# Float32 projections as direct matmuls in place of three products of high and low parts

## The edit

The three projections take the float32 operands as they are: each (half, chunk) is one float32 matmul instead of three on fp32r parts. With that go the parts of the context (GpSimd `context_parts`, two operations a batch), of the normed input (`xnT_high` on ScalarE, `xnT_low` on GpSimd) and of the weights (`weight_high`, `weight_low`). The raw weights get a tile of their own. `Q` moves from stage 3 to stage 2, `V` from stage 0 to stage 2, the second norm's statistics from -2 to -1; the banks of the short tasks and the order within a turn are new on all engines.

```diff
-        xnT = sb("xnT", [P, 2, KC, S], F32R)
-        xnT_full = sb("xnT_full", [P, KC, S])
-        cT = sb("cT", [P, RING, 2, KC, S], F32R)
+        xnT = sb("xnT", [P, KC, S])
...
+        w_raw = sb("w_raw", [P, 3, KC, D])
...
-        w_raw = weT[:, 0:4]
...
-        BANK = {"MTb": 1, "V": 0, "R": 2, "XT": 1, "K": 0, "L": 2, "MTa": 1,
-                "O": 0, "X2T": 1, "Q": 2}
+        BANK = {"Q": 0, "R": 1, "MTb": 2, "V": 0, "K": 2, "L": 0, "MTa": 1,
+                "O": 2, "XT": 0, "X2T": 1}
...
-        STAGE = {"MTb": 0, "V": 0, "R": -3, "XT": 3, "K": 3, "L": -3, "MTa": 1,
-                 "O": -1, "X2T": -2, "Q": 3}
+        STAGE = {"Q": 2, "R": -3, "MTb": 0, "V": 2, "K": 3, "L": -3, "MTa": 1,
+                 "O": -1, "XT": 3, "X2T": -2}
...
-                        g.tensor_copy(cT[:, s, 0], c_sb[:, s]).then_inc(c_chain, 1)
...
-                        g.tensor_tensor(cT[:, s, 1], c_sb[:, s], cT[:, s, 0].bitcast(F32), ALU.subtract).then_inc(c_chain, 1)
...
-                        g.tensor_tensor(xnT[:, 1], xnT_full[:, :, :], xnT[:, 0].bitcast(F32), ALU.subtract).then_inc(xnT_ready, 1)
...
-                        a.activation(xnT[:, 0], xnT_full[:, :, :], ACT.Copy).then_inc(high["XT"], 1)
...
                     for n in range(2):
                         for c in range(KC):
-                            for u, (lp, rp) in enumerate(PARTS):
-                                r = t_.matmul(o[:, n * S:(n + 1) * S], lhs(lp, c, n), rhs(rp, c, n),
-                                              start=(c == 0 and u == 0), stop=(c == KC - 1 and u == len(PARTS) - 1))
+                            r = t_.matmul(o[:, n * S:(n + 1) * S], lhs(c, n), rhs(c, n), start=(c == 0), stop=(c == KC - 1))
                     r.then_inc(made[task], 1)
...
-                        product("Q", lambda u, cc, n: w_part[:, WEIGHT["Q"], u, cc, n * P:(n + 1) * P], lambda u, cc, n: xnT[:, u, cc, :])
+                        product("Q", lambda cc, n: w_raw[:, WEIGHT["Q"], cc, n * P:(n + 1) * P], lambda cc, n: xnT[:, cc, :])
...
-                        product("K", lambda u, cc, n: w_part[:, WEIGHT["K"], u, cc, n * P:(n + 1) * P], lambda u, cc, n: cT[:, s, u, cc, :])
+                        product("K", lambda cc, n: w_raw[:, WEIGHT["K"], cc, n * P:(n + 1) * P], lambda cc, n: c_sb[:, s, cc, :])
...
-                        product("V", lambda u, cc, n: cT[:, s, u, cc, n * P:(n + 1) * P], lambda u, cc, n: w_part[:, WEIGHT["V"], u, cc, :])
+                        product("V", lambda cc, n: c_sb[:, s, cc, n * P:(n + 1) * P], lambda cc, n: w_raw[:, WEIGHT["V"], cc, :])
```

More of the change, by code:

```diff
@@ L133, in xattn_moe @@
         g_rows = sb("g_rows", [P, GR, GT, ROW])
-        w_part = g_rows[:, :, :, :].rearrange("p e g r -> p (e g r)")[:, 0:4 * 2 * KC * D].rearrange(
-            "p (n r c d) -> p n r c d", n=4, r=2, c=KC).bitcast(F32R)
+        w_raw = sb("w_raw", [P, 3, KC, D])
         be_sb = sb("be_sb", [P, E, D])
         weT = sb("weT", [P, E, KC, D])
-        w_raw = weT[:, 0:4]
         far = weT[:, 4:E].rearrange("p e c d -> p (e c d)")[:, 0:FARR * ROW]
@@ L158, in xattn_moe @@
         w_landed = sem("w_landed")
-        w_high = sem("w_high")
-        w_low = sem("w_low")
         we_landed = sem("we_landed")
@@ L178, in xattn_moe @@
         dve_const = sem("dve_const")
-        BANK = {"MTb": 1, "V": 0, "R": 2, "XT": 1, "K": 0, "L": 2, "MTa": 1,
-                "O": 0, "X2T": 1, "Q": 2}
+        BANK = {"Q": 0, "R": 1, "MTb": 2, "V": 0, "K": 2, "L": 0, "MTa": 1,
+                "O": 2, "XT": 0, "X2T": 1}
         TASKS = list(BANK)
         made = {t: sem(f"made_{t}") for t in TASKS}
-        high = {t: sem(f"high_{t}") for t in ("XT",)}
         took = {t: sem(f"took_{t}") for t in TASKS}
@@ L188, in xattn_moe @@
         xn_ready = sem("xn_ready")
-        xnT_ready = sem("xnT_ready")
         high_done = {t: sem(f"high_done_{t}") for t in "QK"}
@@ L203, in xattn_moe @@
         anT_ready = [sem("anT_ready0"), sem("anT_ready1")]
-        c_chain = sem("c_chain")
         rec_done = [sem("rec_done0"), sem("rec_done1")]
@@ L225, in xattn_moe @@
         WEIGHT = {"K": 0, "Q": 1, "V": 2}
-        PARTS = [(0, 0), (0, 1), (1, 0)]
         ROUTE1, ROUTE2 = 7, 6
         ROUTE = ROUTE1 + ROUTE2
-        STAGE = {"MTb": 0, "V": 0, "R": -3, "XT": 3, "K": 3, "L": -3, "MTa": 1,
-                 "O": -1, "X2T": -2, "Q": 3}
+        STAGE = {"Q": 2, "R": -3, "MTb": 0, "V": 2, "K": 3, "L": -3, "MTa": 1,
+                 "O": -1, "XT": 3, "X2T": -2}
         FIRST, LAST = -3, B - 1 + 3
@@ L323, in load_c @@
                         s = slot_of(slot, st)
-                        wait(sp, c_chain, 2 * (i + st - 2))
-                        apart(sp)
+                        for task in "KV":
+                            wait(sp, made[task], i + st - 2)
+                            apart(sp)
                         sp.dma_start(c_sb[:, s], c_v[i + st]).then_inc(c_landed[s], 16)
@@ L371, in store @@
                         sp.dma_start(out_v[i + st], rows[:, s, :, 0:D]).then_inc(store_out[s], 16)
-                relayout("K", 1, 0)
-                relayout("K", 2, 0)
-                relayout("Q", 1, 0)
                 negmax_rows(0, -1)
@@ L379, in turn @@
                 relayout("K", 0, 1)
+                relayout("K", 1, 1)
+                load_x(3)
+                load_residual(0)
                 negmax_rows(1, -1)
-                load_residual(0)
-                load_x(3)
+                store(-3)
                 mask_row(1)
-                store(-3)
+                relayout("K", 2, 1)
                 relayout("Q", 0, 1)
+                relayout("Q", 1, 1)
                 if known == -1:
@@ L390, in turn @@
                     if known == B - 3:
-                        sp.wait_ge(w_low, 3)
                         sp.wait_ge(bias_ready, 3)
@@ L460, in negmax_parts @@
                         g.tensor_tensor(cols[:, :, 2], nm_rest[:, half], cols[:, :, 1], ALU.subtract).then_inc(c, 1)
[L462 to L469, removed]
-                        g.tensor_copy(cT[:, s, 0], c_sb[:, s]).then_inc(c_chain, 1)
-                        pool.wait_ge(c_chain, 2 * b + 1)
-                        apart(pool)
-                        g.tensor_tensor(cT[:, s, 1], c_sb[:, s], cT[:, s, 0].bitcast(F32), ALU.subtract).then_inc(c_chain, 1)
[L475 to L479, removed]
-                        g.tensor_tensor(xnT[:, 1], xnT_full[:, :, :], xnT[:, 0].bitcast(F32), ALU.subtract).then_inc(xnT_ready, 1)
                 def rest_part(task, st):
@@ L565, in scatter @@
                                                  ).then_inc(scat_out[s], 16)
+                rest_part("K", 2)
                 negmax_parts(1, 0)
+                rstd2(-2)
                 rstd1(3)
-                rest_part("K", 2)
-                context_parts(3)
+                low_part("K", 2)
                 rest_part("Q", 2)
-                rstd2(-2)
-                low_part("K", 2)
                 negmax_parts(0, 1)
+                token_and_seen(-3)
                 low_part("Q", 2)
-                xnT_low(3)
-                token_and_seen(-3)
                 residual(0)
@@ L602, in _ @@
             a = nc.scalar
-            def weight_high(n):
-                a.activation(w_part[:, n, 0], w_raw[:, n], ACT.Copy).then_inc(w_high, 1)
             for n, w in (("K", wk), ("Q", wq)):
@@ L645, in xnT_evac @@
                         act.wait_ge(made["XT"], i + st + 1)
[L646 to L651, removed]
                         wait(act, made["Q"], i + st)
-                        a.activation(xnT[:, 0], xnT_full[:, :, :], ACT.Copy).then_inc(high["XT"], 1)
+                        flat("XT", xnT, took["XT"])
                 def x2T_evac(st):
@@ L707, in expert_exp @@
                         a.activation(le[:, :, :], ld[:, :, :], ACT.Exp).then_inc(le_ready, 1)
+                mid_part("K", 2)
                 probabilities(0)
@@ L712, in turn @@
                 probabilities(2)
+                negmax_evac(1, 0)
                 probabilities(3)
-                negmax_evac(1, 0)
-                normalise1(3)
-                values(0)
                 high_part("Q", 2)
+                normalise2(-2)
                 probabilities(4)
                 probabilities(5)
-                mid_part("K", 2)
-                xnT_evac(3)
+                normalise1(3)
+                mid_part("Q", 2)
+                expert_exp(-3)
                 probabilities(6)
                 probabilities(7)
-                mid_part("Q", 2)
-                xnT_high(3)
+                values(2)
                 probabilities(8)
@@ L728, in turn @@
                 projected("K", 3)
-                normalise2(-2)
-                expert_exp(-3)
                 probabilities(10)
+                probabilities(11)
                 negmax_evac(0, 1)
-                probabilities(11)
                 high_part("K", 3)
@@ L736, in turn @@
                 probabilities(13)
```

(56 more changed lines are left out.)

## What the kernel has to compute

```python
def attention(query, key, value, mask, Wq, bq, Wk, bk, Wv, bv, Wo, bo):
    q = split_heads(query @ Wq + bq)
    k = split_heads(key @ Wk + bk)
    v = split_heads(value @ Wv + bv)
    logits = einsum('bhqd,bhkd->bhqk', q, k) / sqrt(16) + mask * -1e9
    ctx = einsum('bhqk,bhkd->bhqd', softmax(logits), v)
    return merge_heads(ctx) @ Wo + bo

def ffn(x, wg, W, b):            # xt: 4096 tokens x 256
    probs = softmax(xt @ wg); idx = argmax(probs)
    mask = one_hot(idx, 8); locations = cumsum(mask) - mask
    mask = mask * (locations < 512)
    gate = sum(probs * mask)
    # each kept token goes to slot (expert, location), is multiplied with W[expert],
    # gets b[expert], and comes back times its gate; a dropped token gets zero

x = x + attention(layernorm(x), ctx, ctx, mask, ...)
x = x + ffn(layernorm(x), wg, W, b)
```

## The kernel as it stood

| | before |
|---|---|
| median of 3 runs (lowest to highest) | 442.84 us (442.5 to 445.01) |
| profiled execution: time, span | 441.2 us, 439.3 us |
| PE (TensorE matmul) busy | 375.1 us (85%) |
| DVE (VectorE) busy | 343.1 us (78%) |
| POOL (GpSimd) busy | 300.6 us (68%) |
| ACT (ScalarE) busy | 282.0 us (64%) |
| granted TensorE clock, mean of the span | 0.931 |
| chain that ended last | PE 68%, DVE 12%, DMA 6%, issue 5%, POOL 3%, ACT 2% |

### Profiler output for the unedited kernel

One profiled execution on the slowest core, in us unless ns is written; L12 is line 12 of the kernel. 1 busy time (PEld: TensorE's weight loads), 2 busy tenths in 40 slices (PEclk: granted clock), 3 DMA queues, 4 the chain that ended last, 5 costly groups with the idle time before them and its releaser, 6 DMA issues.

```text
span 439.3 us, 11904 instructions
## 1 busy us (share of the span) xinstructions
PE 375.1 (85%) x3332; PEld 284.1 (65%) x3332; DVE 343.1 (78%) x936; ACT 282.0 (64%) x580; POOL 300.6 (68%) x552
## 2 busy tenths in 40 slices
PE   0556699999999999999999999999999976199960
PEld 0444477677777777787777878787666554076750
DVE  6106658897999999999999999998999574369970
ACT  2534298887979797887979788888856742022210
POOL 3766755766888888888888788888553355227773
PEclk9965889999999999999999999999999986579995
DMA  6399763645555464655455364555623311285321
GB/s 212 86 259 294 263 177 88 165 138 142 149 146 151 123 174 132 173 155 158 141 144 170 100 178 144 164 154 161 175 63 97 98 50 53 69 262 170 104 94 60
DMA packets 59834, 64.08 MB, mean 146 GB/s; under 512 B 6579, under 2 KB 56725, under 8 KB 59666
## 3 DMA queue, kind: packets, MB, share of 16 engines
q1 hardware_dynamic: 54738, 51.01, 41.5%
q0 software_dynamic: 4224, 12.08, 7.7%
q10 hardware_dynamic: 832, 0.53, 0.4%
HBM read 21.59 MB, written 16.93 MB: 88 GB/s over the span
## 4 chain that ended last, share of the span: by engine, by line
PE 68%; DVE 12%; DMA 6%; issue 5%; POOL 3%; ACT 2%; SPq 1%; POOLq 0%; DVEq 0%; ACTq 0%
PE bank L1011 15%; PE bank L1058 12%; PE bank L1042 12%; PE bank L1028 12%; PE bank L1118 6%; DVE mx L794 4%; DMA qs<-parts 3%; PE bank L1002 3%; PE bank L1219 3%; PE bank L1128 2%; POOL out L596 2%; DMA out<-ks,g_tok 2%; PE bank L1205 1%; DVE an L818 1%; SPq L353 1%
## 5 line engine op out<-in xcount | busy, mean ns | idle before, releaser
L619 ACT ACTIVATE probs<-bank 128x512 f32<-128x512 f32 x256 | 143.4, 593 | 56.8 <-PE bank L1028 55.9
L794 DVE TENSOR_REDUCE mx<-bank 128x2 f32<-128x512 f32 x256 | 164.7, 681 | 18.1 <-PE bank L1042 16.6
L1042 PE MATMUL bank<-ks,qs 99*128 99x256 bf16 x512 | 100.3, 279 | 10.7 <-DMA qs<-parts 6.8
L1028 PE MATMUL bank<-qs,ks 102*128 102x256 bf16 x512 | 98.3, 274 | 1.1 <-ACT probs L619 0.8
L1058 PE MATMUL bank<-probs,v_sb 128*32 128x256 f32 x1024 | 68.7, 385 | 0.1
L1042 PEld LDWEIGHTS bank<-ks,qs 99*128 99x128 bf16 x512 | 44.5, 100 | 30.4 <-DVE mx L794 16.3
L1028 PEld LDWEIGHTS bank<-qs,ks 102*128 102x128 bf16 x512 | 43.4, 98 | 25.0 <-ACT probs L619 11.2
L596 POOL DMA_INDIRECT out<-ks,g_tok x32 | 32.4, 1012 | 21.2 <-DVE ks L969 14.5
L563 POOL DMA_INDIRECT slots_d<-rows,sloti x32 | 33.4, 1044 | 14.9 <-DVE sloti L894 8.3
L1058 PEld LDWEIGHTS bank<-probs,v_sb 128*32 128x32 f32 x1024 | 26.6, 109 | 24.9 <-issue 12.4
L488 POOL TENSOR_TENSOR qk<-qk,parts 128x512 f32<-128x512 f32 x32 | 39.5, 1236 | 3.2 <-ACT parts L678 3.2
(11 more groups left out here) (108 smaller groups left out, 677.0 us busy)
## 6 DMA issues: line engine op xcount, KB each, us to landing
ks<-parts SPq DMA_DIRECT2D x96, 128.0 KB, 2.7
qs<-parts SPq DMA_DIRECT2D x96, 128.0 KB, 2.6
slots_d<-weT POOLq DMA_DIRECT2D x8, 520.0 KB, 7.2
x_sb<-in_x SPq DMA_DIRECT2D x16, 256.0 KB, 3.1
c_sb<-in_ctx SPq DMA_DIRECT2D x16, 256.0 KB, 2.9
xr<-in_x SPq DMA_DIRECT2D x16, 256.0 KB, 2.8
out<-rows SPq DMA_DIRECT2D x16, 256.0 KB, 3.0
g_rows<-slots_d SPq DMA_DIRECT2D x7, 520.0 KB, 5.2
```

The lines of the kernel that those rows point to most:

```text
L619: a.activation(probs[:, n % PROBS], P2[n % 2][:, :], ACT.Exp, scale=SCALE).then_inc(exp_done, 1)
L794: v.tensor_reduce(mx[:, h // HH, :, h % HH], P1[h % 2][:, :].rearrange("p (q t) -> p q t", q=TC), AX.X, ALU.max, negate=True).then_inc(max ...
L1028: r = t_.matmul(P2[n % 2][:, j * S:(j + 1) * S], ks[0:KROWS, slot, h, c * P:(c + 1) * P], qs[0:KROWS, slot, h, :], start=True, stop=True)
L1042: r = t_.matmul(P1[h % 2][:, q * S:(q + 1) * S], qs[0:XROW, s, h, q * P:(q + 1) * P], ks[0:XROW, s, h, :], start=True, stop=True)
```

## Measured

Change in run time: +2.1%.

| | before | after |
|---|---|---|
| median (lowest to highest) | 443.92 us (442.50 to 445.51, 4 runs) | 453.15 us (451.99 to 454.13, 4 runs) |
| ratio to before, 95% interval | | 1.0206 (1.0154 to 1.0258) |
| profiled execution: time, span | 441.2 us, 439.3 us | 454.13 us, 452.4 us |
| TensorE busy | 375.1 us | 390.0 us |
| VectorE busy | 343.1 us | 343.0 us |

The kernel became 9.2 us slower by the medians, although GpSimd lost 49 us and ScalarE 10 us of work. The two profiled spans differ by 13.1 us, more than the medians, since before's is shorter than all four in the table and after's is its longest. The places of the loss are read from the traces, their total from the medians.

What follows compares the result with a forecast made beforehand. TensorE was taken to set the pace of the full loop, so its time per projection counts. Sum: 442.8 + 8.6 (loop) - 1.5 (turn 15) - 3.5 (start) = 446.4 us, range 440.5 to 451.5 us.

Steps and rivals of the forecast that it cites:

- Who sets the pace of the loop: Full loop, 55 to 330 us: TensorE sets the pace, busy 273.27 of 275 us; sparing ScalarE and GpSimd gains nothing.
- The price in the loop: Turns 0 to 12: direct float32 costs 0.22 us more per projection, 0.66 us a turn, 8.6 us in all.
- The start: Before the query projection: two steps of 0.64 + 1.25 us go; with weights' parts and freer GpSimd, 3.5 us less.
- The last turns: Turns 13 and 14 count nothing; the value projection leaves turn 15, where it stood on the chain with 1.48 us.
- The way to a faster kernel that was named: Before the loop fills: GpSimd's relief and reordered relayouts bring first scores some 14 us forward, 436 us; faster by over 1%: 0.08.

## Afterwards

### Why the prediction was wrong

**The cause of the outcome.** Four float32 matmuls hold TensorE longer than twelve fp32r ones, and TensorE has no time to spare. With these instructions exchanged in the changed kernel (twelve fp32r matmuls on a fixed operand, which one added copy of ScalarE fills, all else as it is) it took 441.36 us, a ratio of 0.9952 to before, against 453.15 us and 1.0206. That is 11 to 12 us, of which up to 1.28 us are not arithmetic, since the added copy also moved ScalarE's table load off the chain. So the float32 matmuls cost some 10 to 12 us, and everything else in the change together gives back 1 to 2 us.

**Who sets the pace of the loop: right.** It was forecast that TensorE sets it, and that the work taken from ScalarE and GpSimd is worth nothing there. TensorE was busy for 273.73 of 275 us in the changed kernel too.

**The price in the loop: right, and the rest of a turn missed.** A turn is counted here from one output projection to the next, and turns 1 to 12 are the full loop. Forecast: 0.22 us for each projection, 0.66 a turn, read off the output projection's 1.73 us against 1.51. Measured: 1.73 us each, and between the changed kernel and the same one with fp32r 7.20 us over 11 turns, 0.65 a turn. From before to after the loop lost 8.84 us (215.00 and 223.84 us), 1.64 us more than that, and for the rest nothing had been counted. Taken from each start to the next over the ten turns from 2 to 12, a turn grew by 0.85 us, of which 0.66 lie in the projections and 0.10 in the transposition for the second norm (0.54 us against 0.44). With direct projections in the old orders that transposition took 0.44 us, but the loop was as long, 223.57 us, so what makes the rest was not isolated. The Trainium skill, "FP8 and Floating Point Precision", section "TensorE Precision Notes", says that true float32 makes four passes through the array. The trace agrees: 1.73 / 4 = 0.43 us for one float32 matmul of 256 columns, where the bf16 matmuls of the same width follow each other at 0.11 us (two from 210.03 to 210.25 us in the changed kernel).

**The start: a step that failed.** Forecast: 3.5 us less by shorter preparation, and float32 priced from turn 0 on only, with six projections or 1.3 us ahead of the output projection of turn 1; that makes 2.2 us less. Measured: 0.16 us less. The gain was there, and larger than 3.5: with fp32r matmuls in the changed kernel the output projection of turn 1 began at 78.79 us, 5.1 us ahead of before. The float32 matmuls took 3.7 to 5.0 us of it back. They were priced for six projections at 0.22 us, but thirteen stand in the start (eleven before), some of them on the chain and at a lower rate: the first query projection took 3.75 us for float32 and 2.90 us for fp32r, a difference of 0.85. The remaining 1.28 us at most is ScalarE's table load. It had lain at 2.82 us, ahead of the weights' parts; with these gone it stood at 11.06 us, on the chain. The forecast counted the weights' parts as a gain alone. The first norm began 0.24 us earlier, at 12.36 against 12.60 us.

**The last turns: the step that failed most.** Forecast: 1.5 us less, since the value projection leaves turn 15, and nothing else. Measured: turns 12 to 16, from output projection to output projection, took 4.27 us more. What was counted fits a run: with direct projections in the old orders turn 15 (from the output projection of turn 14 to that of turn 15) took 13.87 us against 15.14, 1.27 us less. But the new orders, taken for nearly neutral, cost more than that once the loop empties: turns 12 to 16 took 65.77 us with them and 60.41 us with direct projections in the old orders. TensorE is no longer the engine that every turn waits for there; from turn 12 to 14 it was busy for 35.45 of 38.25 us and VectorE for 35.75. With fp32r in the changed kernel these turns took the same 65.77 us, so a cheaper projection doesn't shorten them. Moving the slot locations (a VectorE task) alone back behind the transposed sums took 3.31 us off them, and the kernel took 450.89 us; moving the second norm alone back took 2.13 us off them and cost 2.95 us in the loop. The two were not tried together.

**The sum.** Forecast: +3.6 us, 446.4 us, up to 451.5. Measured by the medians: +9.2 us. By the two traces, which differ by 13.1 us and so overstate the loss by 3.9, the forecast was missed by 2.0 us in the start, by 1.6 us in the full loop and by 5.8 us in the last turns. So the largest error is the end, with an order that fills the loop well and empties badly; the second is the start, where most of float32 was not priced. The way to a faster kernel that was named, first scores some 14 us earlier, was too large: in the changed kernel they came at 34.11 us, 2.0 us earlier than the 36.08 of before.

**What stays open.** Direct projections in the old orders reached the output projection of turn 1 at 93.28 us, 9.5 us later than with the new ones. So the new orders were worth that much to the float32 form. 5.6 us of it were there at the first scores (39.70 us against 34.11), for which TensorE waited 12.35 us for the relayout of the queries, against 6.06; which change of order brings that was not taken apart. The arithmetic of before in the new orders took 469.33 us with my own placing of the extra operations, and doesn't tell the orders' cost.

### What to carry to other kernels

On an engine without idle time, compare two forms of a product by the time from the start of each to the start of the next work, and not by the count of instructions or by what they spare other engines: four matmuls replaced twelve and were slower. Price such an exchange in every part of the run, and in the start at the rate that rows of the start show; there the difference was 0.85 us for the first query projection and not 0.22. When an engine's first operation is taken out, look for what it carried: here a table load of 1.28 us moved onto the chain. Read a new order of tasks apart in the start, the full loop and the emptying turns: what is free under the loop's busiest engine can cost microseconds as soon as another one sets the pace.

### What the runs showed of the hardware

A small operation of VectorE can last as long as an operation of GpSimd beside it. The timelines of the two engines in the changed kernel, late in turn 14:

```profile
345.95 1.27 POOL L488 TENSOR_TENSOR xr<-xr,bo_sb 128x512 f32<-128x512 f32 x1
```

```profile
346.12 1.11 DVE L837 TENSOR_TENSOR slotf<-slotf,late 128x2 f32<-128x2 f32 x1
```

VectorE's operation on two elements a partition, 0.16 us in most turns, starts within GpSimd's and ends with it: 346.12 + 1.11 = 347.23 and 345.95 + 1.27 = 347.22 us. In the changed kernel the conversion of the slot numbers had a median of 1066 ns, and with the task moved 169 ns. The Trainium skill, "SBUF — State Buffer", section "SBUF: two separate sides", describes this for a VectorE operation with two inputs in SBUF, as this one, against a GpSimd operation that reads SBUF: the two engines share a port pair that one instruction holds for its whole length, while the other fully blocks. The trace agrees. So the place of a tiny VectorE task against GpSimd's long ones is worth looking up in the trace: here it was some 0.9 us of VectorE in most turns. In the full loop it was free (223.84 us, and 223.63 with the task moved). How much of the 3.31 us won in the last turns is this was not separated from a wait: in turn 15 VectorE stood 5.11 us at this task for TensorE's sums.

The trace records a float32 matmul of 256 columns as two instructions about 216 ns apart (1.73 us for the eight of one projection), so counts of matmuls must not be compared across types.

ScalarE's table load took 1.28 us in every run and stood right ahead of its first operation, wherever that was: at 2.82 us before, at 11.06 us in the changed kernel, and at 2.81 us with the added copy in it.
